# Attention scores from rounded parts: 14 of 16 units of a pair instead of 13

### Which function is being tuned?

```python
q = _rmsnorm(einsum('bsd,ed->bse', x, Wq)); k = ...; q = _rope(q, pos); k = _rope(k, pos)
k_all = jnp.concatenate([kc, k], axis=1)          # 512 cached keys and 32 new ones
scores = jnp.einsum('bqhd,bkhd->bhqk', q, k_all) * SCALE
scores = jnp.where(valid[:, None, None, :], scores, -1e+30)
probs = jax.nn.softmax(scores, axis=-1)
o = jnp.einsum('bhqk,bkhd->bqhd', probs, v_all)
...
```

### What does the change do?

Unit 7 of each pair of sequences (the last of the first sequence) leaves the list of units that are scored whole. The lists that are derived from it (`split_units`, `group_heads`) change with it: the group of units 4 to 7 makes high and low queries of four heads and no longer of three.

```diff
         SPLITS, KEYS_AHEAD, QUERIES_AHEAD = 2, 3, 4
-        WHOLE = (0, 7, 8)
+        WHOLE = (0, 8)
         PAIR = 2 * HK
```

### Where does the old version spend its time?

The page is one execution under the profiler, slowest core; times in us unless marked ns, Lnnn a source line. Parts: engine busy times, 40 slices in busy tenths (PEclk is TensorE's granted clock), DMA queues, the critical chain, the costliest instruction groups (busy, mean ns, idle before and its releaser), DMA issues. The chain is left out here.

```text
span 2024.6 us, 51654 instructions
## 1 busy us (share of the span) xinstructions
PE 1986.4 (98%) x15184; PEld 1816.7 (90%) x15184; DVE 1616.7 (80%) x5063; ACT 1606.0 (79%) x3902; POOL 639.8 (32%) x827
## 2 busy tenths in 40 slices
PE   7999999999998999999999999999999999998998
PEld 6888888888887999999999999999999999998997
DVE  2678777777767988888888888888888888876997
ACT  3278888888878888888888888888888888885554
POOL 0067667667662212212212212212212212220000
PEclk9999999999998999999999999999999999999999
DMA  6744444433357788788788788779789778781111
GB/s 180 193 136 128 120 121 130 125 112 103 105 170 229 257 277 296 258 278 300 251 281 299 254 278 302 261 269 303 255 274 302 262 268 302 263 287 58 43 53 48
DMA packets 344561, 426.61 MB, mean 211 GB/s; under 512 B 31953, under 2 KB 279633, under 8 KB 344466
## 3 DMA queue, kind: packets, MB, share of 16 engines
q1 hardware_dynamic: 307072, 292.95, 45.8%
q0 software_dynamic: 36288, 132.14, 19.2%
q10 hardware_dynamic: 1106, 0.38, 0.1%
HBM read 370.68 MB, written 54.67 MB: 210 GB/s over the span
## 5 line engine op out<-in xcount | busy, mean ns | idle before, releaser
L1192 PE MATMUL outs<-probs_t,v_seq 128*128 128x128 f32 x4096 | 541.0, 275 | 0.0
L984 DVE CUSTOM_DVE_ANT_0 scored<-scores,mask_rows 128x544 f32<-128x544 f32 x512 | 368.4, 720 | 168.7 <-issue 149.5
L1192 PEld LDWEIGHTS outs<-probs_t,v_seq 128*128 128x128 f32 x4096 | 497.6, 192 | 0.1
L1058 ACT ACTIVATE probs<-scored,top 128x544 f32<-128x544 f32 x512 | 388.4, 759 | 2.4 <-DVE top L984 2.3
L1087 ACT ACTIVATE probs_t<-cached_t 128x512 f32<-128x512 f32 x512 | 304.3, 594 | 41.2 <-PE cached_t L1173 39.6
L1069 ACT ACTIVATE k_hi<-k_seq 128x544 fp32r<-128x544 f32 x416 | 275.3, 662 | 42.6 <-PE scores L1159 41.1
L1173 PE MATMUL cached_t<-ident,probs 128*128 128x128 f32 x2048 | 308.3, 273 | 0.6 <-ACT probs_t L1087 0.6
L1003 DVE TENSOR_TENSOR k_lo<-k_seq,k_hi 128x544 fp32r<-128x544 f32 x416 | 294.6, 708 | 9.2 <-ACT k_hi L1069 7.5
L944 POOL COPY rows_now<-value_rows 128x4 uint32 (+1 forms) x63 | 19.7, 312 | 836.5 <-PE outs L1192 836.5
L946 POOL DMA_INDIRECT v_seq<-in_v_cache,rows_now x252 | 252.7, 1003 | 91.3 <-issue 91.0
L1159 PE MATMUL scores<-k_lo,q_hi 128*128 128x288 f32 x832 | 275.3, 331 | 5.4 <-DVE top L984 5.3
(11 more groups left out here) (181 smaller groups left out, 3555.1 us busy)
## 6 DMA issues: line engine op xcount, KB each, us to landing
k_seq<-in_k_turned SPq DMA_DIRECT2D x1024, 128.0 KB, 5.3
q_kept<-x_in SPq DMA_DIRECT2D x128, 256.0 KB, 2.3
q_seq<-q_kept SPq DMA_DIRECT2D x64, 512.0 KB, 6.7
mask_rows<-mask_rows_kept SPq DMA_DIRECT2D x64, 272.0 KB, 4.7
v_seq<-in_w_turned SPq DMA_DIRECT2D x48, 256.0 KB, 3.7
v_kept<-x_in SPq DMA_DIRECT2D x128, 64.0 KB, 2.4
v_seq<-in_wo_turned SPq DMA_DIRECT2D x16, 512.0 KB, 4.0
k_kept<-x_in SPq DMA_DIRECT2D x32, 256.0 KB, 2.3
```

The source lines that it names most:

```text
L984: nc.vector.tensor_tensor_reduce(scored[:, unit % 2, :], scores[:, FIRST:LAST], mask[par][:, :], -SCALE, 3.0e38, ALU.add, ALU.min, top[:, ...
L1058: nc.scalar.activation(probs[:, s, :], scored[:, unit % 2, :], ACT.Exp, bias=top[:, s:s + 1], scale=-1.0, accum_out=total[:, s:s + 1]).the ...
L1192: ins = nc.tensor.matmul(outs[:, i, quad * P:(quad + 1) * P], v_seq[par][:, c, h * D:(h + 1) * D], probs_t[:, unit % 2, c, :], start=(c == ...
```

### How fast was the old version?

| what | before |
|---|---|
| time, median of 3 (lowest to highest) | 2030.49 us (2030.48 to 2031.82) |
| profiled execution: time, span | 2026.42 us, 2024.6 us |
| busy share of the span: PE, DVE, ACT | 98%, 80%, 79% |
| 700 to 1700 us: busy PE, DVE, ACT | 1000.0, 843.4, 859.3 us |
| one pair, start of unit 4's scores to the same of the next pair (1208.35 to 1244.31) | 35.96 us |
| values' matmuls of one unit to the next scores, whole unit (1217.12 less 1216.23) and split (1219.29 less 1218.48) | 0.89 us, 0.81 us |
| split unit to split unit, TensorE without a wait (1225.89 less 1223.80) | 2.09 us |
| start of a mask to the start of the scores that wait for it (1222.84 to 1223.80) | 0.96 us |
| granted TensorE clock, share of full | 1.00 |

### What did the forecast say?

TensorE was taken to bound the attention phase. A 0.35 us loss at unit 7 plus 0.1 us for the fourth head made 0.45 us in 32 pairs, 14 us, lowered to 11 us: 2041 us, range 2029 to 2051.

### Faster or slower?

The kernel now needs 0.85% more time.

The kernel takes 2047.38 us (median of 6 runs, 2047.08 to 2048.54) where it took 2030.49 us in the same comparison (6 runs, 2029.49 to 2031.82). The ratio is 1.0085 (95% interval 1.0075 to 1.0095): 17 us slower.

A forecast was written before the change was run, and what follows sets the result against it.

The forecast's parts named there:

- Slower, since added work on ScalarE and VectorE outweighs TensorE's saving.: Whole kernel: 2041 us expected; slower by over 0.2% given 0.77, within 0.2% 0.13, faster by over 0.2% 0.10.
- The mask of unit 6 starts 0.7 us later.: On VectorE, the mask that started at 1213.64 waits for rounding, subtraction, scalings and low queries until 1214.4, some 0.7 us later.
- Unit 7's scores start 0.43 us later.: On TensorE, unit 7's scores wait for unit 6's mask: 1214.4 plus 0.72 and hand-over 0.24 gives 1215.3, not 1214.87.
- Unit 7's own scores are 0.08 us shorter, and start 0.08 us sooner behind the values' matmuls.: On TensorE, split scores take 0.84 us, not 0.92, and start 0.08 us sooner: 0.16 us less per pair, 5 us in all.
- The fourth head: In units 4 to 7's low queries, one more head puts 0.1 us ahead of the mask unit 3 already waits for.
- Nothing is caught up later.: Behind unit 8 TensorE is again the bound and gives nothing back, so 0.45 us in 32 pairs stays 14 us.
- The discount to 0.35 us.: The loss per pair, 0.45 us by the sum, was taken as 0.35 us, 11 us, because the hand-overs are rough.
- The strongest way to the other side: Rounding comes in time, unit 6's mask keeps its slack, only TensorE's 0.16 us remains: 5 us less, 2025; faster had 0.10.

### Why was the prediction right, and which of its terms were too small?

A pair is 16 units, each one key head of one sequence; unit 7 is the one that is now scored from rounded parts. For that ScalarE rounds its keys (L1069), VectorE subtracts (L1003), and TensorE multiplies the parts (L1159); the queries are split likewise, once for four units (high queries L1080, low queries L1012). The copies of heads (L1123) are ScalarE's copies of the preceding pair's results. The mask (L984) is VectorE's reading of a unit's scores; it frees the one scores buffer for the next unit. Behind the scores TensorE makes the transposes of an earlier unit's probabilities (L1173), which ScalarE copies (L1087), and then the values' matmuls (L1192). A step is the time from the start of one unit's scores to the start of the next unit's.

The main cause: unit 7's rounding of keys falls on ScalarE just where it is late with the copies of the preceding pair's heads, and the subtraction that waits for it holds the mask of unit 6, without which TensorE can't score unit 7. In each pair TensorE stands 0.5 us there, at 2.77 us from unit 6's scores to unit 7's instead of 2.26. With the copies of heads cut short, and rounding and subtraction left full, the changed kernel took 2028.39 us instead of 2047.38; with rounding and subtraction both cut it took 2029.45; with unit 0 split in place of unit 7, the same work away from the copies, 2032.97. The late rounding is most of it and not all: with the rounding alone cut to 32 of 544 columns the kernel took 2033.51 us and the step 2.36 us, so 0.41 of the 0.51 us come with the wait for the rounding, and 0.10 with VectorE's own longer work between the two masks.

- *Slower, since added work on ScalarE and VectorE outweighs TensorE's saving.* Right: 17 us slower, ratio 1.0085, forecast 2041 us with 2029 to 2051.
- *The mask of unit 6 starts 0.7 us later.* Right: counted from unit 6's scores it went from 1.03 us (1212.61 to 1213.64) to 1.80 us (1222.15 to 1223.95). That the chain fits so closely is in part luck: the subtraction started 0.70 us behind the rounding's start (1221.59 to 1222.29), where the sum let it start after 0.55, and the low queries took 0.48 us of VectorE's time (1223.47 to 1223.95) and not 0.55.
- *Unit 7's scores start 0.43 us later.* They came 0.51 us later. Most of the difference is a slip in the sum: the mask's start at 1214.4, its 0.72 us and a hand-over of 0.24 us make 1215.36 and not 1215.3, which is 0.49 us later.
- *Unit 7's own scores are 0.08 us shorter, and start 0.08 us sooner behind the values' matmuls.* The first came (0.82 instead of 0.92 us to the transposes). The second could not be gained, as the mask decides the start, and the net sum had left it out rightly. With unit 7's rounding and subtraction both cut, the kernel was even with before (2029.45 us): there the shorter scores pay for the fourth head.
- *The fourth head (units 4 to 7 now make low queries of four heads, not three) costs 0.1 us a pair, ahead of a mask that TensorE already waits for.* Right in kind, 0.13 us in size: with the fourth head alone the kernel before took 2032.73 us, 4 us more by the ratio of 1.0020.
- *Nothing is caught up later.* Right: the ten steps away from this place and from the fourth head's sum to 21.59 us a pair against 21.58.
- *The discount to 0.35 us.* This is the term that was mis-sized. The sum gave 0.35 + 0.10 = 0.45 us a pair, 14 us; for "rough hand-overs" it was lowered to 0.35 us, 11 us. The trace gives 0.51 - 0.09 + 0.13 = 0.55 us, 17.6 us. No row spoke for a smaller loss: without the discount the forecast would have been 2045 us, and with 1215.36 in the sum as well (0.41 + 0.10 us a pair) 2047 us.
- *Not seen:* the transposes of that step wait too (1.16 us behind the scores and not 0.84), as the new rounding also delays ScalarE's copy of the probabilities. By itself this adds nothing, since it runs beside VectorE's longer chain; but it is why taking the subtraction away gave back only 5 us (2042.21 us), and taking the rounding away, which relieves both chains, 14 us (2033.51 us).

The strongest way to the other side, 2025 us if the rounding came in time, was not met. Its condition names most of the loss but not all: with the rounding cut to 32 columns, so that it is in time, the kernel took 2033.51 us, as VectorE's own work still holds the mask of unit 6 and the fourth head costs its 0.13 us a pair. With the copies of heads cut the rounding is in time as well and the kernel took 2028.39 us, but there the mask of unit 5 also comes sooner (1.05 us behind its scores and not 1.20), and no run shows what the kernel before gains by that cut.

The Trainium skill, "ScalarE: Activation LUTs", section "What ACT_TABLE_LOAD costs", puts an ACTIVATE with immediate operands at 186 ns plus 0.833 ns per column, with 93 ns of overlap behind it: an estimate of 0.64 us for 544 columns and 0.55 us from start to start. This trace agrees, with 0.66 us as the mean of the 448 roundings and 0.54 us from the start of unit 7's to the next instruction (1221.59 to 1222.13).

### What carries over to other kernels?

Price added work at its place in the engine's order: find what that engine does just ahead of it, and whether TensorE's next instruction waits for its result; a mean of 86% busy between 700 and 1700 us left ScalarE no room at this place, and the same work seven units earlier in the order cost 3 us and not 17. Where two engines' chains end close together, removing one shows only the gap to the other, so cut both before ruling either out. A sum worked out from start-to-start distances deserves no discount that no row supports.

### What did the runs show that was not expected?

TensorE's busy share stayed at 98% while the kernel lost 17 us, because the modelled ends of matmuls cover most gaps: the step from unit 6 to 7 has 0.55 us over the undisturbed distances (0.32 before the transposes, 0.23 before the scores), and the timeline prints 0.17 of it as idle. Only the starts show it. The Trainium skill, "Perfetto Trace Analysis", section "Identifying the Most-Contended Engine", says that the busy share of matmuls is not a good measure of how close a kernel is to roofline. By these numbers the trace agrees, and here the share was no measure of a loss either.

In the kernel before, ScalarE's exponentials grow longer as it falls behind with the copies of heads: 0.75 us at 1209.03, 0.77 at 1211.32, 0.79 at 1213.47, 0.82 at 1215.37 and 1217.13. The next instruction still starts 0.73 us behind the one at 1215.37 (1216.10), as it did behind the one at 1209.03 (0.74, 1209.77). What grew is the time to the end of an instruction, not its share of the engine. The gathers of values that GpSimd issues here from 1213.65 us on do not explain it: beside those from 1195.21 and 1231.92 us on the exponentials have 0.74 to 0.76 us, and in the changed kernel with the copies of heads cut they have at most 0.78 us between 700 and 1700 us, where the kernel before reaches 0.84. Why the ends move is not known.
